# A graph layer of gathers and one-hot sums on one core: VectorE's edge loop split in two, the first 84 bodies with other steps in another order

## The chip, the cores and the metric

The kernel runs on one core of one Trainium2 chip. The metric is the device time in microseconds of one execution; shown are the median and the spread of three runs, and the time of one more run that was taken with the hardware profiler.

## The reference, cut to what matters

A pre-normalised graph layer on 12,500 nodes with 160 features each (64 scalars and 32 vectors of 3) and 200,000 edges that are sorted by their destination:

```python
h = jnp.maximum(_layernorm(x), 0.0)
x1s, x1v = ...                                   # linear maps of h, gated by node scalars
weight = silu(edge_length_embedded @ W_fc1) @ W_fc2      # 192 per edge: w0, w1 (64), w2, w3 (32)
gs, gv = x1s[edge_src], x1v[edge_src]                    # the gather
mid0a = w0 * gs * e_s
mid0b = w3 * (einsum('euc,ec->eu', gv, e_v) / sqrt(3))   # a sum over the 3 components
mid1a = w1[:, :, None] * gs[:, :, None] * e_v[:, None, :]
mid1b = w2[:, :, None] * gv * e_s[:, :, None]
agg = segment_sum(edge_feat, edge_dst) / 4               # 384 features a node
out = x + C_S * (self maps of h) + C_X * (maps of agg, gated by node scalars)
```

Every array is float32, and the whole is computed, nothing left out.

## The kernel before, in words

**Before the edges.** The nodes are normalised and mapped in 98 windows of 128 (L570 to L691 on VectorE, L786 to L816 on TensorE). The mapped rows go to a table x1 in device memory, 640 bytes a row, and the self part stays on the chip in `nodes`. This takes the first 118 us or so.

**The edges.** The 200,704 padded edges are 1568 tiles of 128. Two tiles are a pair, two pairs a quad, and a body of every engine's loop has two quads (`BQ`), so 4 pairs or 8 tiles; there are 196 bodies and 784 pairs. All buffers of a pair are rings of `BP` = 4 pairs: the gathered rows `G`, the weights `wts`, the products `prod` and the one-hot matrices `hot` (the last three are shown as "work" in the trace).

For one pair the engines do this:

- SyncE (L333 to L342) loads indices, edge attributes and lengths.
- GpSimd (L388 to L405) takes one credit of `g_free` and issues two indirect DMAs (L402), one a tile. Each gathers 128 rows of x1 into `G`, and its end counts up `gathered`.
- TensorE computes the edge weights three pairs ahead: `first_maps` (L825, through the helper's L818) once in 4 pairs, `second_map` (L836) for each. Its own in-order work on pair n is: second map of pair n+3, wait for `prod_ready`, then two `tile_sum` (L916), a product of each tile's one-hot matrix with its 384 edge features, added up in PSUM.
- ScalarE (`scale`, L475) takes `w_ready` and one credit of `wts_free`, and writes the weights times the edge attributes with 8 activations; once in two pairs it computes the Silu (L450).
- VectorE (`pair`, L733) waits for both gathers and for `wts_ready`, and then issues six instructions: `dot` (L739), the vector products (L740), the scalar products of the two tiles (L745, twice; the second gives back `g_free`), the sum of `dot` over the 3 components (L749, a TENSOR_REDUCE, gives `prod_ready`), and after a credit of `prod_free` the one-hot matrices of the next pair's two tiles in one TENSOR_TENSOR (`make_hot`, L730, gives `wts_free`).

**Windows.** As the edges are sorted, a tile mostly adds to the window of the tile before it. Where the next window begins, VectorE makes one more one-hot matrix (`hotx`, L701) and finishes an earlier window's output (L710 to L717), ScalarE moves the sums (L483, L487), and TensorE carries, turns and mixes them (L870, L889, L879). A word a quad, read from `row`, tells each engine how many windows begin. There are 98 windows over the 784 pairs: few where many edges go to few nodes, at the start, and more later.

**What sets the order.** Nothing is scheduled by a tool. Each engine has its program as written, a loop over the bodies (`quads`, L233), and the engines meet only in counting semaphores. `take` (L222) waits for n and subtracts n; its waits are shown in the trace as L224. The credits at the start are `BP` for `g_free` (L325), `BP` - 1 for `wts_free` (L464, and one more from the first `make_hot`, L777) and `BP` - 1 for `prod_free` (L695).

## Time and profile before

| | us |
|---|---|
| median of 3 runs | 2219.72 (2218.79 to 2226.14) |
| the profiled execution | 2218.67 |
| its span, first to last instruction | 2216.9 |
| TensorE busy | 2120.2 (96%) |
| ScalarE busy | 1846.5 (83%) |
| VectorE busy | 1740.7 (79%) |
| GpSimd busy | 1596.1 (72%) |

How to read it: a share of busy time counts the time in which at least one instruction of the engine runs. A matmul's end is modelled, and back-to-back matmuls overlap, so 96% is not TensorE at its peak. GpSimd's row counts the indirect DMAs (the building of their descriptors), and neither what the engine does between two of them nor the transfer itself, which starts behind it. The idle time before a group, with its releaser, stands in its row after the second bar. "issue" is time in which the engine waited for nothing that the profile shows, and "POOLq L224" a wait whose last part was GpSimd's own sequencer at line 224.

### The profile page before, as it was taken

The page shows a single profiled execution, that of the slowest core. Times are in us where ns is not written, and L with a number is a line of the kernel's source. Part 1 is how long each engine was busy: PE and PEld are TensorE (multiplying, and loading weights), DVE is VectorE, ACT ScalarE, POOL GpSimd, SP SyncE. Part 2 cuts the span into 40 slices and gives each one's busy share as a digit, 9 for nine tenths or more (in the row PEclk, how much of TensorE's full clock was granted, in tenths as well). Part 3 has the DMA queues.
Part 4 walks back from the last instruction along what each step waited for, and adds up shares of the span by engine and source line. Part 5 has one row for each costly group of instructions (what it writes and reads, how often), then busy time and mean ns, then how long its engine had stood idle before and what let it go on. Part 6 is the DMA issues. An engine that isn't in the chain of part 4 may idle for free. (4 is left out here: it accounts for less than half of the span.)

```text
span 2216.9 us, 65251 instructions
## 1 busy us (share of the span) xinstructions
PE 2120.2 (96%) x9843; PEld 1465.5 (66%) x9844; DVE 1740.7 (79%) x5511; ACT 1846.5 (83%) x7080; POOL 1596.1 (72%) x1595
## 2 busy tenths in 40 slices
PE   7989999999999999999999999999999999999998
PEld 7966665666666666666666666666666666666676
DVE  8957777777777777777778888787888888888887
ACT  5878888888888888888888888888888888888886
POOL 1057777777777777777777777777777777777774
PEclk9989999999999999999999999999999999999999
DMA  6522322233333333333333333333333333333333
GB/s 185 158 70 68 69 68 69 68 69 71 71 71 74 73 74 74 74 74 79 74 77 74 77 78 77 80 77 78 77 79 79 80 81 77 83 81 76 81 81 65
DMA packets 252613, 176.76 MB, mean 80 GB/s; under 512 B 147565, under 2 KB 223062, under 8 KB 252590
## 3 DMA queue, kind: packets, MB, share of 16 engines
q0 software_dynamic: 75792, 129.45, 23.8%
q1 hardware_dynamic: 147936, 30.87, 7.0%
q10 hardware_dynamic: 28862, 16.16, 2.5%
q8 instruction: 11, 0.18, 0.0%
q14 instruction: 12, 0.10, 0.0%
HBM read 160.24 MB, written 16.05 MB: 80 GB/s over the span
## 5 line engine op out<-in xcount | busy, mean ns | idle before, releaser
L402 POOL DMA_INDIRECT G<-x_table,idx x1568 | 1586.3, 1012 | 532.3 <-issue 388.6
L475 ACT ACTIVATE work<-bank_b,attr 128x96 f32<-128x96 f32 x6272 | 1511.5, 392 | 323.1 <-ACTq L224 297.8
L916 PE MATMUL bank_c<-work 128*128 128x384 f32 x3136 | 1184.6, 498 | 34.2 <-PEq L224 21.3
L916 PEld LDWEIGHTS bank_c<-work 128*128 128x128 f32 x3136 | 548.3, 190 | 344.2 <-issue 162.4
L836 PEld LDWEIGHTS bank_b<-wfc,hid 128*128 128x128 f32 x3148 | 545.2, 190 | 234.9 <-issue 83.6
L836 PE MATMUL bank_b<-wfc,hid 128*128 128x192 f32 x3148 | 647.0, 328 | 21.1 <-PEq L224 21.1
L745 DVE TENSOR_TENSOR work<-work,G 128x256 f32<-128x256 f32 x1568 | 594.0, 420 | 0.0
L739 DVE TENSOR_TENSOR dot<-G,work 128x192 f32<-128x192 f32 x784 | 280.0, 357 | 374.6 <-DVEq L224 321.8
L730 DVE TENSOR_TENSOR work<-iota_f,rel 128x256 f32<-128x256 f32 x785 | 327.9, 418 | 23.3 <-DVEq L224 21.8
L749 DVE TENSOR_REDUCE work<-dot 128x64 f32<-128x192 f32 x784 | 286.1, 365 | 0.0
L740 DVE TENSOR_TENSOR work<-G,work 128x192 f32<-128x192 f32 x784 | 277.0, 353 | 0.0
L450 ACT ACTIVATE hid<-bank_a 128x512 f32<-128x512 f32 x394 | 275.0, 698 | 0.0
L818 PE MATMUL bank_a<-lens,wfc 64*128 64x256 f32 (+1 forms) x1574 | 225.6, 403 | 11.5 <-PEq L224 9.5
L818 PEld LDWEIGHTS bank_a<-lens,wfc 64*128 64x128 f32 x1574 | 140.1, 186 | 64.7 <-issue 58.3
L879 PEld LDWEIGHTS bank_o<-fold,aggT 128*128 128x128 f32 x588 | 85.5, 190 | 52.9 <-issue 45.3
L879 PE MATMUL bank_o<-fold,aggT 128*128 128x128 f32 (+1 forms) x588 | 96.3, 300 | 8.5 <-PEq L224 6.8
L870 PE MATMUL bank_c<-work,hotx 128*128 128x384 f32 x194 | 78.9, 488 | 1.1 <-PEq L224 1.1
L801 PE MATMUL bank_c<-wn,work 128*128 128x128 f32 (+1 forms) x588 | 79.5, 273 | 0.0
L801 PEld LDWEIGHTS bank_c<-wn,work 128*128 128x128 f32 x588 | 76.5, 199 | 0.4 <-ACT work L427 0.3
L791 PE MATMUL bank_b<-ident,work 128*128 128x128 f32 x294 | 51.2, 286 | 15.7 <-DVE work L597 15.7
L483 ACT COPY aggT<-bank_t 128x384 f32<-128x384 f32 x98 | 56.7, 578 | 7.3 <-ACTq L224 7.3
L487 ACT COPY agg<-bank_c 128x384 f32 (+1 forms) x98 | 58.9, 601 | 0.0
(88 smaller groups left out, 532.7 us busy)
## 6 DMA issues: line engine op xcount, KB each, us to landing
G<-x_table,idx POOLq DMA_INDIRECT x1568
lens<-in_len_T SPq DMA_DIRECT2D x396, 20.0 KB
xw<-in_x ACTq DMA_DIRECT2D x98, 80.0 KB
out<-outs ACTq DMA_DIRECT2D x97, 80.0 KB
xin<-in_x SPq DMA_DIRECT2D x13, 560.0 KB, 5.7
x_table<-nodes SPq DMA_DIRECT2D x13, 560.0 KB, 3.4
idx<-in_src_q SPq DMA_DIRECT2D x396, 2.0 KB
attr<-in_attr_q SPq DMA_DIRECT2D x394, 8.0 KB
```

The lines of the kernel that those rows point to most:

```text
L402: pool.indirect_dma_start(out=G[:, n, j, :], out_offset=None, in_=x1, in_offset=bass.IndirectOffsetOnAxis(ap=idx[:, s, h * 2 + j:h * 2 + j ...
L450: nc.scalar.activation(hid[:, s, :], bank_a[s][:], ACT.Silu).then_inc(hid_ready, 1)
L475: op = nc.scalar.activation(wts[:, r, j, c, :], bank_b[h][:, col:col + MID], ACT.Copy, scale=attr[:, s, 2 * h + j, c:c + 1])
L730: return nc.vector.tensor_tensor(hot[:, n], iota_f[:].unsqueeze(1).to_broadcast([P, 2, P]), rel[:, cols].unsqueeze(2).to_broadcast([P, 2, ...
L739: nc.vector.tensor_tensor(dot[:, h], gv, wts[:, n, :, 1:4, S:MID], ALU.mult).then_inc(dot_done, 1)
L740: op = nc.vector.tensor_tensor(prod[:, n, :, 1:4, S:MID], gv, wts[:, n, :, 0:1, S:MID].to_broadcast([P, 2, 3, V]), ALU.mult)
L745: op = nc.vector.tensor_tensor(prod[:, n, j, :, 0:S], wts[:, n, j, :, 0:S], G[:, n, j, 0:S].unsqueeze(1).to_broadcast([P, 4, S]), ALU.mult)
L749: nc.vector.tensor_reduce(prod[:, n, :, 0, S:MID], dot[:, h].rearrange("p j c u -> p j u c"), AX.X, ALU.add).then_inc(prod_ready, 1)
L818: return nc.tensor.matmul(bank_a[s][:, a:z], wfc1[h:h + HALF, :], lens[h:h + HALF, a:z], start=True, stop=True, skip_group_check=True)
L836: op = nc.tensor.matmul(bank_b[h][:, 2 * MID * j:2 * MID * (j + 1)], hid[:, s, P * (2 * h + j):P * (2 * h + j + 1)], wfc2[:], start=True, ...
L879: op = nc.tensor.matmul(to[:, :, f:f + width], aggT[:, P * c:P * (c + 1)], fold[:, at:at + 2 * width], start=c == 0, stop=True, skip_group ...
L916: op = nc.tensor.matmul(bank_c[:, bass.ds(q, 1), 0:FEAT].rearrange("p o f -> p (o f)"), hot[:, n, j, :], prod[:, n, j].rearrange("p c f -> ...
```

## The change

VectorE's loop over the bodies becomes two loops that run one after the other: bodies 0 to 83 (`EARLY` = 84, 336 pairs) with a new `spread_pair`, and bodies 84 to 195 with `pair` as it was. In `spread_pair`

- the one-hot matrices of the next pair are two TENSOR_SCALAR of 128 x 128 with one per-partition scalar (`make_hot_tile`), where one TENSOR_TENSOR of 128 x 256 was. The first stands behind `dot`, the second at the end of the pair;
- the TENSOR_REDUCE stands behind the vector products and ahead of the scalar products, where it was behind them;
- `g_free` is given by the first one-hot tile, and so frees the rows of the pair before; the credit at the start is `BP` - 1, and a drain between the two loops gives the missing one;
- `wts_free` is given by the last scalar product and not by the one-hot (the credit at the start is `BP` on ScalarE, and the first `make_hot` gives none);
- `prod_ready` is given by the second one-hot tile and not by the reduce;
- `prod_free` is taken behind `dot` and not behind the reduce.

No other engine's loop changes.

```diff
--- before.py
+++ after.py
@@ -30,6 +30,8 @@
 TILES = QUADS * QT
 BT = BQ * QT
 BP = BT // 2
+EARLY = 84
 AHEAD = 4
 EP = TILES * P
@@ -230,7 +232,7 @@
             eng.wait_ge(row_loaded, 16)
             return eng.value_load(row[0:1, 2 * QUADS:2 * QUADS + 1], min_val=1, max_val=NB)
-        def quads(eng, table, quad, between):
+        def quads(eng, table, quad, between, early=None, turn=None):
@@ -245,21 +247,28 @@
             def window():
                 return eng.snap(win, min_val=0, max_val=NB - 1)
+            def body(g, one):
+                for s in range(BQ):
+                    def fetch():
+                        eng.reg_load(words[(s + 1) % BQ],
+                                     row[0:1, bass.ds(g * BQ + (table * QUADS + s + 1), 1)])
+                    one(s, g, eng.snap(words[s]), enter, window, fetch)
             with eng.Fori(0, reps) as rep:
                 eng.reg_load(words[0], row[0:1, table * QUADS:table * QUADS + 1])
                 with eng.If(rep > 0):
                     between(enter)
                     eng.nop()
-                eng.addr_align(BLOCK, max_nops=4)
-                with eng.Fori(0, BODIES) as g:
-                    for s in range(BQ):
-                        def fetch():
-                            eng.reg_load(words[(s + 1) % BQ],
-                                         row[0:1, bass.ds(g * BQ + (table * QUADS + s + 1), 1)])
-                        quad(s, g, eng.snap(words[s]), enter, window, fetch)
+                loops = [(0, BODIES, quad)] if early is None else [(0, EARLY, early), (EARLY, BODIES, quad)]
+                for first, end, one in loops:
+                    if first:
+                        turn()
+                    eng.addr_align(BLOCK, max_nops=4)
+                    with eng.Fori(first, end) as g:
+                        body(g, one)
         def field(eng, value, j):
@@ -322,7 +331,7 @@
             for k in range(2):
                 sp.wait_ge(x1_stored[k], 16 * (NCH // 2 + k))
-            sp.sem_inc(g_free, BP)
+            sp.sem_inc(g_free, BP - 1)
             reps = passes(sp)
             sp.wait_ge(len_mapped, 1)
@@ -389,7 +398,7 @@
                 with pool.If(rep > 0):
                     take(pool, g_free, BP)
                     pool.inc_swdge_sem(gathered, [16 * BODIES] * BT, mode="sub")
-                    pool.sem_inc(g_free, BP)
+                    pool.sem_inc(g_free, BP - 1)
                     pool.nop()
                 pool.addr_align(64, max_nops=4)
                 with pool.Fori(0, QUADS // LQ):
@@ -461,7 +470,7 @@
             nc.scalar.activation(fold[96:128, 0:192], bank_o[96:128, 0:192], ACT.Copy)
             nc.scalar.activation(fold[:, 192:448], bank_o[:, 192:448], ACT.Copy).then_inc(fold_done, 1)
-            act.sem_inc(wts_free, BP - 1)
+            act.sem_inc(wts_free, BP)
             act.sem_inc(out_stored, 16)
             act.sem_inc(xw_loaded, 16)
@@ -729,6 +738,34 @@
             def make_hot(n, cols):
                 return nc.vector.tensor_tensor(hot[:, n], iota_f[:].unsqueeze(1).to_broadcast([P, 2, P]),
                                                rel[:, cols].unsqueeze(2).to_broadcast([P, 2, P]), ALU.is_equal)
+            def make_hot_tile(n, j, col):
+                return nc.vector.tensor_scalar(hot[:, n, j, :], iota_f[:], rel[:, col], None, ALU.is_equal)
+            def spread_pair(s, h, g, round_):
+                n = s * 2 + h
+                ahead = (n + 1) % BP
+                for j in range(2):
+                    dve.wait_ge(gathered[n * 2 + j], round_)
+                take(dve, wts_ready)
+                gv = G[:, n, :, S:D].rearrange("p j (c u) -> p j c u", c=3)
+                nc.vector.tensor_tensor(dot[:, h], gv, wts[:, n, :, 1:4, S:MID], ALU.mult).then_inc(dot_done, 1)
+                take(dve, prod_free)
+                make_hot_tile(ahead, 0, bass.ds(g * BT + (n * 2 + 2), 1)).then_inc(g_free, 1)
+                op = nc.vector.tensor_tensor(prod[:, n, :, 1:4, S:MID], gv,
+                                             wts[:, n, :, 0:1, S:MID].to_broadcast([P, 2, 3, V]), ALU.mult)
+                if h:
+                    op.then_inc(idx_free, 1)
+                take(dve, dot_done)
+                nc.vector.tensor_reduce(prod[:, n, :, 0, S:MID], dot[:, h].rearrange("p j c u -> p j u c"),
+                                        AX.X, ALU.add)
+                for j in range(2):
+                    op = nc.vector.tensor_tensor(prod[:, n, j, :, 0:S], wts[:, n, j, :, 0:S],
+                                                 G[:, n, j, 0:S].unsqueeze(1).to_broadcast([P, 4, S]), ALU.mult)
+                op.then_inc(wts_free, 1)
+                make_hot_tile(ahead, 1, bass.ds(g * BT + (n * 2 + 3), 1)).then_inc(prod_ready, 1)
             def pair(s, h, g, round_):
                 n = s * 2 + h
@@ -751,10 +788,10 @@
                 take(dve, prod_free)
                 make_hot((n + 1) % BP, bass.ds(g * BT + (n * 2 + 2), 2)).then_inc(wts_free, 1)
-            def quad(s, g, word, enter, window, fetch):
+            def quad_of(one, s, g, word, enter, window, fetch):
                 round_ = dve.snap(g * 16 + 16).with_bounds(min_val=16, max_val=16 * BODIES)
                 for h in range(2):
-                    pair(s, h, g, round_)
+                    one(s, h, g, round_)
                     if h == 0:
                         fetch()
                     two = dve.snap((word >> (2 * FIELD * h)) & ((1 << 2 * FIELD) - 1))
@@ -774,8 +811,17 @@
                 entered(enter(), slice(TILES - 1, TILES), slice(NB, NB + 1))
             take(dve, prod_free)
-            make_hot(0, slice(0, 2)).then_inc(wts_free, 1)
-            quads(dve, 0, quad, between)
+            make_hot(0, slice(0, 2))
+            def quad(*a):
+                quad_of(pair, *a)
+            def spread_quad(*a):
+                quad_of(spread_pair, *a)
+            def last_rows_free():
+                dve.drain().then_inc(g_free, 1)
+            quads(dve, 0, quad, between, spread_quad, last_rows_free)
             for k in range(NB, NB + 4):
                 output(k - 4, k % 2)
```

What moves on VectorE, in the order in which the instructions stand. "work" is `prod` or `hot`, "waits" names the semaphores that the instruction waits for (each after a `take` or a wait in the code), and an ISA row is address arithmetic of the engine's sequencer. Before, the first pair of a body, from the loop's head on:

```order
L739 TENSOR_TENSOR dot<-G,work 128x192 [waits gathered1,wts_ready,gathered0]
L740 TENSOR_TENSOR work<-G,work 128x2x3x32
L745 TENSOR_TENSOR work<-work,G 128x4x64 x2
L749 TENSOR_REDUCE work<-dot 128x2x32 [waits dot_done]
L730 ISA [waits prod_free]
L730 TENSOR_TENSOR work<-iota_f,rel 128x256
```

Of the change, the last pair of an early body (the other three have the same seven instructions):

```order
L754 TENSOR_TENSOR dot<-G,work 128x192 [waits gathered7,wts_ready,gathered6]
L743 ISA [waits prod_free]
L743 TENSOR_SCALAR work<-iota_f,rel 128x128
L757 TENSOR_TENSOR work<-G,work 128x2x3x32
L762 TENSOR_REDUCE work<-dot 128x2x32 [waits dot_done]
L765 TENSOR_TENSOR work<-work,G 128x4x64 x2
L743 ISA
L743 TENSOR_SCALAR work<-iota_f,rel 128x128
```

The wait for `prod_free` stands one instruction behind `dot` and not four, the TENSOR_REDUCE has three instructions in front of it and not four, and the two scalar products and a one-hot tile stand between it and the end of the pair.

The second place is the seam of the two loops on VectorE, behind the last instructions of an early body:

```order
L270 REGISTER_ALU
L270 COMPARE_AND_BRANCH
L269 ISA
L270 UNCONDITIONAL_BRANCH
L270 ISA
L776 TENSOR_TENSOR dot<-G,work 128x192 [waits gathered1,wts_ready,gathered0]
```

The loop's branch stands there a second time. From L776 on the rows are those of the kernel before, with other line numbers.

## Rows read from the trace of the kernel before

**Rows 1.** Groups of instructions from 144.2 to 1004.2 us (busy us, mean ns | idle before)

```profile
L402 POOL DMA_INDIRECT G<-x_table,idx x657 | 661.1, 1006 | 200.2 <-issue 169.1 <-POOLq L224 31.1
...
L749 DVE TENSOR_REDUCE work<-dot 128x64 f32<-128x192 f32 x329 | 120.2, 365 | 0.0
```

**Rows 2.** Waits of GpSimd from 144.2 to 1004.2 us

```profile
POOL G L402 <- issue: 169.1, 555, 0.3
POOL G L402 <- POOLq L224: 31.1, 102, 0.3
```

**Rows 3.** One line, L402, over the whole program (duration ns min/median/max)

```profile
L402 POOL DMA_INDIRECT G<-x_table,idx x1568: 940/947/2202, 118.6 to 2195.4; - x196
```

**Rows 4.** Groups of instructions from 1004.2 to 2195.5 us

```profile
L402 POOL DMA_INDIRECT G<-x_table,idx x896 | 910.6, 1016 | 281.9 <-issue 216.8 <-POOLq L224 64.9 <-DVE work L745 0.3
```

**Rows 5.** TensorE alone, timeline of four pairs and one window late in the program

```profile
2040.67 1.45 PE L916 MATMUL bank_c<-work 128*128 128x384 f32 x4
...
2042.61 1.45 PE L916 MATMUL bank_c<-work 128*128 128x384 f32 x4
...
2045.71 1.56 PE L916 MATMUL bank_c<-work 128*128 128x384 f32 x4
...
2049.50 1.45 PE L916 MATMUL bank_c<-work 128*128 128x384 f32 x4
```

**Rows 6.** VectorE and GpSimd, timeline of one pair in the early stretch (start us, us, engine)

```profile
297.04 0.95 POOL L402 DMA_INDIRECT G<-x_table,idx  x1 [0.31 <-issue]
297.32 0.36 DVE L739 TENSOR_TENSOR dot<-G,work 128x192 f32<-128x192 f32 x1 [0.79 <-DVEq L224]
...
297.87 0.76 DVE L745 TENSOR_TENSOR work<-work,G 128x256 f32<-128x256 f32 x2
...
298.29 1.15 POOL L402 DMA_INDIRECT G<-x_table,idx  x1 [0.30 <-issue]
...
298.54 0.37 DVE L749 TENSOR_REDUCE work<-dot 128x64 f32<-128x192 f32 x1
...
298.83 0.41 DVE L730 TENSOR_TENSOR work<-iota_f,rel 128x256 f32<-128x256 f32 x1
...
299.84 0.36 DVE L739 TENSOR_TENSOR dot<-G,work 128x192 f32<-128x192 f32 x1 [0.60 <-DMA G<-x_table,idx]
```

**Rows 7.** Timeline, three further gathers, each with what VectorE starts beside it

```profile
342.57 0.98 POOL L402 DMA_INDIRECT G<-x_table,idx  x1 [0.30 <-issue]
342.64 0.37 DVE L749 TENSOR_REDUCE work<-dot 128x64 f32<-128x192 f32 x1
...
343.20 0.42 DVE L730 TENSOR_TENSOR work<-iota_f,rel 128x256 f32<-128x256 f32 x1 [0.19 <-DVEq L224]
...
548.95 1.51 POOL L402 DMA_INDIRECT G<-x_table,idx  x1 [0.30 <-issue]
...
549.56 0.36 DVE L749 TENSOR_REDUCE work<-dot 128x64 f32<-128x192 f32 x1
...
1004.15 0.98 POOL L402 DMA_INDIRECT G<-x_table,idx  x1 [0.30 <-issue]
```

**Rows 8.** Timeline, a gather beside a one-hot of a window entry (L701), no reduce near

```profile
2178.89 0.95 POOL L402 DMA_INDIRECT G<-x_table,idx  x1 [0.31 <-issue]
...
2179.16 0.35 DVE L701 TENSOR_SCALAR hotx<-iota_f,dst_i,nb 128x128 f32<-128x128 f32 x1 [1.01 <-DVEq L224]
```

**Rows 9.** Groups of VectorE instructions, shapes apart: operations with per-partition scalars

```profile
L701 DVE TENSOR_SCALAR hotx<-iota_f,dst_i,nb 128x128 f32<-128x128 f32 x97 | 33.9, 349 | 23.6 <-issue 12.3 <-DVEq L224 11.1
...
L658 DVE TENSOR_SCALAR mm<-mm,flag 128x13 f32<-128x13 f32 x1 | 0.2, 234 | 0.1
```

**Rows 10.** Timeline, the first gathers and the first pair

```profile
118.57 1.04 POOL L402 DMA_INDIRECT G<-x_table,idx  x1 [40.72 <-POOLq L224]
...
126.20 0.95 POOL L402 DMA_INDIRECT G<-x_table,idx  x1 [0.30 <-issue]
126.86 0.36 DVE L739 TENSOR_TENSOR dot<-G,work 128x192 f32<-128x192 f32 x1 [10.69 <-DVEq L224]
```

## The prediction

> **What bounds the kernel now.** I split the span where the change splits the work: the first 84 bodies are 672 gathers, and counted in the timeline the 673rd starts at 1004.15 us. I read the groups of instructions of that stretch first [rows 1]. A gather occupies GpSimd for 1006 ns on average, with 200.2 / 657 = 0.305 us of idle time ahead of each: together 1.311 us, 2.62 us a pair, and 672 of them give 881 us, which is the whole stretch (118.6 to 1004.15 us). The list of GpSimd's waits then tells whether these 0.305 us are waits for anybody: no entry is longer than 0.3 us, and each is 0.30 us on average [rows 2]. So GpSimd never waits for a buffer there. It is the bound of the early stretch, and the other engines follow it.
>
> What could a faster VectorE give then? Nothing by itself. But the length of a gather is not fixed. Half of all last 0.947 us or less, the shortest 0.940 [rows 3], against the mean of 1.006. Above a floor of 0.945 us the early stretch thus holds 672 x 0.061 = 41 us. Behind it the mean is 1016 ns with 0.315 of idle time [rows 4], and the change touches nothing there.
>
> TensorE has room early. Back to back, its work on a pair starts 1.94 us after the one before, 3.10 us where the first maps lie between, and 3.79 us with a window [rows 5]. Four pairs are 3 x 1.94 + 3.10 = 8.92 us, 2.23 a pair, and a window adds 1.85 us. Early: 336 x 2.23 + 17 windows (counted) x 1.85 = 781 us, against 881 for GpSimd now and 672 x 1.25 = 840 at the floor.
>
> **What stretches a gather.** The timeline of one pair shows it [rows 6]. The gather at 297.04 lasts 0.95 us, with `dot` and products beside it. The next, at 298.29, lasts 1.15; in it start a scalar product, the TENSOR_REDUCE at offset 0.25 and the one-hot at 0.54. Three more [rows 7]: reduce at offset 0.07, gather 0.98 us; reduce at 0.61, gather 1.51 us; and in the first the one-hot starts 0.56 us behind the reduce, not 0.29 as usual, yet the gather takes what others with that offset take. Over all gathers of the timeline the rule reads: from 0.06 to 0.33 us of offset the length grows one for one, from 0.95 to 1.22 (the points 0.07 and 0.25 lie on that line); about 0.38 it is 0.95 again; from there to 0.58 it grows once more, at about 0.6 it jumps to 1.5, and where the reduce starts between two gathers it is 0.95. That is how a short step inside the gather looks that can't go on while the reduce runs. I take the reduce as the cause: a gather with `dot` and products beside it takes 0.95, and a one-hot that starts later changes nothing.
>
> The Trainium skill says otherwise ("SBUF — State Buffer", Who interferes with whom): VectorE and GpSimd share a pair of ports under an exclusive lock, `tensor_reduce` on this chip "never contends", and the ones that do are copies and TENSOR_SCALAR in a two-port mode. On the reduce the trace disagrees (1.15 and 0.98 against 0.95 us); on TENSOR_SCALAR see below. By the page alone the change removes no contender and adds two a pair, so the sum below would be a loss.
>
> **The change, step by step, in the early loop.**
>
> *The reduce is moved.* What sets VectorE's phase is the gather: the second gather of a pair ends at 297.99 and `dot` of the pair starts at 299.84, 1.85 us later, released by that DMA [rows 6]. Now the reduce starts 1.22 us behind `dot`, so 3.07 behind the end of the gather. Undisturbed, GpSimd starts its next gathers 0.305, 1.555 and 2.805 us behind that end: the reduce falls 0.26 us into the third. As the stretched gathers start the later ones later, it settles near 0.15 to 0.2, which costs the 0.11 to 0.12 us a pair that I find (2 x 0.061). After the change `dot` (0.28 us from start to start), a one-hot tile and the vector products (0.27) stand ahead of it. The reduce then starts about 0.82 behind `dot`, 2.67 behind the gather's end: 0.13 us before the third gather starts, and 0.17 behind the end of the second at 2.50. That is in the gap, where it costs nothing. Its cover is 0.15 us on either side; a tile that takes 0.1 us more or less doesn't leave it.
>
> How much of the 41 us goes? Not all. Behind a window VectorE is late and catches up, and the reduce sweeps over all offsets. Of the 41 us I find 12 in the 8 gathers behind each of the 17 early window entries (added up from the timeline), and 29 in all the others. I take the 29 as gone and the 12 as kept. Bounds: all 41 gone, or none.
>
> *The one-hots.* One TENSOR_TENSOR of 0.42 us becomes two TENSOR_SCALAR. The nearest rows: 0.234 us for 13 columns with one scalar, 0.349 for 128 columns with two [rows 9]. A tile thus takes 0.23 to 0.35, some 0.27 from start to start, and a pair 2 x 0.27 - 0.34 = 0.2 us more. VectorE idles 0.60 us ahead of `dot` [rows 6]; with a period of 2.50 instead of 2.62 there are still 0.3 left of it. On the path: 0. Without that cover it would be 336 x 0.2 = 67 us. Do the tiles stretch gathers? The nearest row is the window's TENSOR_SCALAR: at offset 0.27, with no reduce near, the gather takes 0.95 [rows 8]. I counted eleven such entries at offsets of 0.11 to 0.27 and fifteen at 0.61 to 0.74, and none of these gathers is longer than the reduce before or behind the one-hot explains. I price the tiles at 0; the upper bound is a rival.
>
> *The semaphores.* `g_free` for a pair's rows comes with the next pair's first tile, about 3.1 us behind `dot` instead of 1.2. GpSimd wants these rows four pairs later, 10 us behind its first gather of the pair; `dot` stands at 2.2 + 1.85 = 4.05, so 2.9 us of room remain where 4.7 were. It hides a late VectorE of up to about 4.7 us behind a gather's end; window entries reach 3.9 early (the largest that I found). Cost 0. The wait for `prod_free` stands 1.2 us earlier, and behind it now queue the products and the reduce; it needs TensorE's first tile of two pairs before, and `prod_ready` of that pair lies 2 x 2.50 + 0.28 - 2.05 = 3.2 us ahead of it, against TensorE's 1.94 us for a whole pair. `prod_ready` comes about 0.45 us later (2.05 instead of 1.6 behind `dot`): TensorE starts later by that, and with 2.23 of 2.50 us a pair it holds the pace. `wts_free` comes a little earlier, for ScalarE, which is three pairs ahead.
>
> *The start.* With one credit less the fourth pair's gather, at 126.20 us now, waits for the first pair's first tile. `dot` starts at 126.86 [rows 10], the tile ends about 0.6 later, at 127.45: +1.3 us, once. A drain and a branch at the seam: under 0.2 us, beside a gather.
>
> **Sum.** -29 + 1.3 = -27.7 us. The profiled execution took 2218.67 us, 1.8 more than its span and 1.05 less than the median of 2219.72. The last 112 bodies have the same work, the same start and so the same length. 2218.67 - 27.7 = 2191.
>
> **The rivals.**
>
> *A. The tiles block gathers (slower).* Each would hold what GpSimd needs, as the reduce does. For it: it is a mechanism of this kernel for one of VectorE's operations. Against it: rows 8. The first tile starts 0.28 behind `dot`, which is offset 0.58 of the second gather, next to the reduce's 1.51 us. If a tile costs what a reduce costs now, 0.12 us, two of them less the reduce are +0.12 x 336 = +41 us: 2260. At offset 0.6 and 0.57 us each pair it would be far more, 2370. It decides as soon as a tile costs over 0.06 us on average. This is also the rule of the page above.
>
> *B. The phase is not what I worked out,* or the cause is a product beside the reduce and moves with it. Then the stretching goes on at some other offset: 2212 to 2222. For it: the offsets come from one pair's rows, and spread over all offsets a reduce would cost about as much as now. Against it: the room of 0.15 us on both sides.
>
> *C. The later `prod_ready` makes the chain over TensorE and ScalarE late* where windows lie close, near body 84 (0.1 window a pair, 2.23 + 0.2 = 2.43 us against the floor of 2.50), and GpSimd then waits for `g_free`. That eats a third to two thirds of the gain: 2200 to 2210. Against it: on average TensorE still has 59 us of room.
>
> **How the numbers follow.** The forecast has 0.73, its own range 2179 (all 41 us gone) to 2200. A has 0.08, B 0.11, C 0.08. About 0.3% (6.7 us) is what a measurement of this kernel can tell from no change. Faster: the forecast, C and a little of B, 0.82. Same: most of B, 0.09. Slower: A and a rest of B, 0.09. The range takes in the forecast and C and leaves out A and most of B: 2177 to 2212.
>
> **What would show it.** Early, the mean gather falls from 1006 to 965 ns or less, its idle time stays 0.305 us, and a pair takes 2.54 to 2.55 us; the reduce starts between gathers; the seam lies near 976 us; the late groups keep 1016 ns. I am wrong if gathers of 0.95 us are still the minority while the reduce lies between them (then it isn't the cause), if gathers with a tile at 0.1 to 0.6 us of offset are long (A), or if GpSimd shows waits over 0.3 us early (C).

## The result and the profile after

| | before | after |
|---|---|---|
| median | 2222.17 us (2216.66 to 2226.14, 7 runs) | 2205.06 us (2199.33 to 2211.23, 7 runs) |
| ratio | | 0.9927 [0.9912, 0.9941] |
| profiled execution, its span | 2218.67, 2216.9 | 2209.14, 2207.3 |

The change gains 17.1 us, 0.7%. The forecast was 27.7. The groups of GpSimd first, for the early and the late stretch of the changed kernel (line, operation, count; then busy us and mean ns of one; then idle time before them with what ended it); its gathers are at L411, and they answer to [rows 1] and [rows 4]:

```profile
L411 POOL DMA_INDIRECT G<-x_table,idx x656 | 636.7, 971 | 201.6 <-issue 103.1 <-POOLq L226 96.8 <-DVE work L743 1.8
...
L411 POOL DMA_INDIRECT G<-x_table,idx x896 | 916.4, 1023 | 283.9 <-issue 211.9 <-POOLq L226 72.0
```

The early mean fell from 1006 to 971 ns (965 or less was forecast), and the idle time ahead of a gather is 201.6 / 656 = 0.307 us, as before but for one wait. The late mean is 1023 where it was 1016. GpSimd's waits in the early stretch (total us, count, the longest), which answer to [rows 2]:

```profile
POOL G L411 <- issue: 103.1, 338, 0.4
POOL G L411 <- POOLq L226: 96.8, 317, 0.5
POOL G L411 <- DVE work L743: 1.8, 1, 1.8
```

One real wait stands there, 1.8 us for a `g_free` that now comes with the first one-hot tile. The timeline shows the start, which answers to [rows 10], and one early pair, which answers to [rows 6] (start us, length, engine and line; in brackets the idle time before it):

```profile
124.41 0.94 POOL L411 DMA_INDIRECT G<-x_table,idx  x1 [0.30 <-issue]
...
127.54 0.36 DVE L754 TENSOR_TENSOR dot<-G,work 128x192 f32<-128x192 f32 x1 [11.89 <-DVEq L226]
...
127.81 0.28 DVE L743 TENSOR_SCALAR work<-iota_f,rel 128x128 f32<-128x128 f32 x1
...
128.89 0.94 POOL L411 DMA_INDIRECT G<-x_table,idx  x1 [3.53 <-POOLq L226]
...
139.26 0.29 DVE L743 TENSOR_SCALAR work<-iota_f,rel 128x128 f32<-128x128 f32 x1 [7.17 <-DVEq L226]
...
140.33 0.94 POOL L411 DMA_INDIRECT G<-x_table,idx  x1 [6.75 <-POOLq L226]
...
299.62 0.95 POOL L411 DMA_INDIRECT G<-x_table,idx  x1 [0.30 <-issue]
...
299.93 0.36 DVE L754 TENSOR_TENSOR dot<-G,work 128x192 f32<-128x192 f32 x1 [0.53 <-DVEq L226]
300.29 0.32 DVE L743 TENSOR_SCALAR work<-iota_f,rel 128x128 f32<-128x128 f32 x1
300.49 0.35 DVE L757 TENSOR_TENSOR work<-G,work 128x192 f32<-128x192 f32 x1
300.76 0.37 DVE L762 TENSOR_REDUCE work<-dot 128x64 f32<-128x192 f32 x1
300.87 0.95 POOL L411 DMA_INDIRECT G<-x_table,idx  x1 [0.30 <-POOLq L226]
301.05 0.75 DVE L765 TENSOR_TENSOR work<-work,G 128x256 f32<-128x256 f32 x2
...
301.72 0.28 DVE L743 TENSOR_SCALAR work<-iota_f,rel 128x128 f32<-128x128 f32 x1
...
302.12 0.94 POOL L411 DMA_INDIRECT G<-x_table,idx  x1 [0.30 <-issue]
...
302.46 0.36 DVE L754 TENSOR_TENSOR dot<-G,work 128x192 f32<-128x192 f32 x1 [0.47 <-DVEq L226]
```

In the pair, the reduce (300.76) starts between two gathers, as forecast, but it ends behind the start of the next one at 300.87, and that gather takes 0.95 us. The reduce starts 0.83 us behind `dot` there; over the early stretch the median is 0.74 us, and in about a quarter of the pairs it is 0.83 or more. At the start, the first tile is done at 128.09, and the fourth pair's gather starts at 128.89, after 3.53 us of idle time. A third reading, all tiles of L743 (min, median and max of the duration in ns):

```profile
L743 DVE TENSOR_SCALAR work<-iota_f,rel x672: 271/285/532, 127.8 to 991.7; 128x128 f32<-128x128 f32 x168
```

A tile takes 285 ns, inside the 234 to 349 of [rows 9]; from the start of one to the start of the next instruction it is 0.20 us, not the 0.27 of the prediction.

For the comparisons below the gathers are split into three parts by their number: 1 to 16, 17 to 672, and the 896 late ones. "Excess" is the sum over a part's gathers of the length above the floor of 0.945 us. "Behind windows" are the 8 gathers behind each of the 17 early window entries. These figures are added up over all gathers of each trace:

| us | first 16 | early stretch | early excess: behind windows / all others | late stretch | late excess |
|---|---|---|---|---|---|
| before | 25.6 | 860.0 | 11.8 / 28.3 | 1191.3 | 63.9 |
| after | 30.3 | 838.3 | 12.4 / 4.4 | 1199.0 | 69.7 |
| difference | +4.7 | -21.7 | +0.6 / -23.9 | +7.7 | +5.8 |

With -0.5 us ahead of the first gather and +0.3 behind the last these make, but for rounding, the -9.5 between the two profiled executions. The late +7.7 is in code that didn't change, and it didn't come again: in `change_again`, the same kernel profiled a second time, the three parts differ from before by +3.8, -20.9 and +0.2 us, -16.9 together, and the two ends by +3.2.

### The profile page after: what moved, and what is told of

Its sections match the earlier page's. It is cut to its first block and busy times, and to the rows that moved or that the text cites. A ratio compares the mean times of both kernels' runs of the same rounds, so it can differ in the third digit from the quotient of the medians.

```text
span 2207.3 us, 65926 instructions
## 1 busy us (share of the span) xinstructions
PE 2130.9 (97%) x9843; PEld 1459.8 (66%) x9844; DVE 1765.0 (80%) x5847; ACT 1848.1 (84%) x7080; POOL 1578.7 (72%) x1595
## 5 line engine op out<-in xcount | busy, mean ns | idle before, releaser
L411 POOL DMA_INDIRECT G<-x_table,idx x1568 | 1568.9, 1001 | 540.5 <-issue 317.7
L776 DVE TENSOR_TENSOR dot<-G,work 128x192 f32<-128x192 f32 x448 | 159.8, 357 | 170.3 <-DVEq L226 154.7
L743 DVE TENSOR_SCALAR work<-iota_f,rel 128x128 f32<-128x128 f32 x672 | 217.9, 324 | 15.3 <-DVEq L226 14.4
L739 DVE TENSOR_TENSOR work<-iota_f,rel 128x256 f32<-128x256 f32 x449 | 189.1, 421 | 16.7 <-DVEq L226 16.1
```

Of the source, the lines that this page charges most:

```text
L411: pool.indirect_dma_start(out=G[:, n, j, :], out_offset=None, in_=x1, in_offset=bass.IndirectOffsetOnAxis(ap=idx[:, s, h * 2 + j:h * 2 + j ...
L739: return nc.vector.tensor_tensor(hot[:, n], iota_f[:].unsqueeze(1).to_broadcast([P, 2, P]), rel[:, cols].unsqueeze(2).to_broadcast([P, 2, ...
L743: return nc.vector.tensor_scalar(hot[:, n, j, :], iota_f[:], rel[:, col], None, ALU.is_equal)
```

## The experiments

Two theories, called R and P in the expectations. R is that of the prediction: a gather is held while a TENSOR_REDUCE runs. P came from the traces of before and after: a gather's request, some 0.04 us behind its start, is held while VectorE runs a TENSOR_TENSOR with both inputs in SBUF (the on-chip memory of all these buffers; PSUM is the one in which TensorE adds up), and a reduce is a hole in which the gather gets through. Each gather (those behind 150 us) is put down to what VectorE ran 0.04 us after the gather's start. The last 0.07 us of an instruction's shown length are not counted, as the next one starts in them:

| VectorE runs | before: gathers, excess us | after: gathers, excess us |
|---|---|---|
| scalar products | 566, 91.4 | 347, 65.5 |
| vector products | 92, 4.3 | 101, 11.0 |
| `dot` | 73, 3.8 | 67, 5.5 |
| one-hot TENSOR_TENSOR | 123, 2.7 | 114, 3.0 |
| sums of a window's output, TENSOR_TENSOR | 35, 0.6 | 33, 0.4 |
| TENSOR_REDUCE | 63, 0.1 | 268, 0.0 |
| TENSOR_SCALAR (one-hot tiles L743) | none | 19, 0.2 |
| TENSOR_SCALAR (one-hots of windows) | 29, 0.5 | 35, 0.6 |
| SCALAR_TENSOR_TENSOR, one input in PSUM | 41, 0.0 | 35, 0.0 |
| nothing | 525, 0.2 | 531, 0.2 |

Nearly all excess sits on gathers that start under a TENSOR_TENSOR. The 268 that start under a reduce have none. `dot`, the vector products and the one-hots show little because most of their gathers come in the instruction's first 0.08 us: in before 181 of 288 do, and 179 of these aren't lengthened. The scalar products hold nearly all: of the 28.3 us that before has early outside the windows' surroundings, 27.4 sit on the 216 gathers that start under the second one. The length follows it too. Where the second scalar product starts 0.30 us ahead of an early gather the median is 947 ns, at 0.24 us 998, at 0.16 us 1077, at 0.08 us 1158, at 0.04 us 1199, and where it starts with the gather 947: that gather gets its turn between the two. One starts 0.335 us after the other, so a gather gets its turn when the running one ends.

**No reduce at all.** In `sum_two_adds`, before's kernel with the reduce written as two additions:

```diff
-                nc.vector.tensor_reduce(prod[:, n, :, 0, S:MID], dot...).then_inc(prod_ready, 1)
+                nc.vector.tensor_tensor(part[:, h], dot[:, h, :, 0, :], dot[:, h, :, 1, :], ALU.add).then_inc(dot_done, 1)
+                take(dve, dot_done)
+                nc.vector.tensor_tensor(prod[:, n, :, 0, S:MID], part[:, h], dot[:, h, :, 2, :],
+                                        ALU.add).then_inc(prod_ready, 1)
```

> The kernel before, with the TENSOR_REDUCE of every pair replaced by two TENSOR_TENSOR additions in the same place (no TENSOR_REDUCE is left in the edge loop). Theory R (on record with the prediction): the TENSOR_REDUCE stretches the gathers. Then no gather is stretched any more: the mean falls from 1006 ns early and 1016 late to about 950 in both, and the time falls by 60 us or more. Theory P (a new one, from the changed kernel's trace): a gather can't begin while VectorE runs a TENSOR_TENSOR with both inputs in SBUF, and waits for its end; the TENSOR_REDUCE is harmless, and the gather's first 0.04 us count. Then this kernel still starts its gathers inside the second scalar product, the early mean stays between 1000 and 1020 ns, and the time is that of the kernel before within 10 us, more likely a little longer, since two more TENSOR_TENSOR lie about.

Measured: 1.1566 [1.1541, 1.1591]. It has no reduce, and its early gathers are still stretched, 994 ns on average, 26.5 us outside the windows' surroundings where before has 28.3. One of them in its timeline:

```profile
306.23 0.35 DVE L741 TENSOR_TENSOR work<-G,work 128x192 f32<-128x192 f32 x1
...
306.50 0.75 DVE L746 TENSOR_TENSOR work<-work,G 128x256 f32<-128x256 f32 x2
306.53 1.21 POOL L403 DMA_INDIRECT G<-x_table,idx  x1 [0.30 <-issue]
...
307.17 0.22 DVE L750 TENSOR_TENSOR part<-dot 128x64 f32<-128x64 f32 x1
...
307.54 0.23 DVE L752 TENSOR_TENSOR work<-part,dot 128x64 f32<-128x64 f32 x1
```

The gather at 306.53 starts 0.03 us behind the first scalar product and takes 1.21 us, 0.265 more than the floor; the first scalar product ends at 306.50 + 0.335 = 306.84, which is 0.27 behind the request at 306.57. That refutes R: stretched gathers need no reduce. P had the mean at 1000 to 1020 ns, 6 too high, and the time within 10 us of before; it is 347 us slower. The time itself shows something else: the added wait stands between two short instructions, `dot` is now preceded by 0.56 us of VectorE's own sequencer, and an early pair takes 2.83 us, where one of before takes 2.58 (medians). GpSimd then waits for VectorE. This cost was in no theory.

**The reduce at other places.** All three have the early loop alone changed. `sum_first` has `dot`, vector products, reduce, both scalar products; `sum_between` puts the reduce between the two scalar products. Both keep the one-hot as one TENSOR_TENSOR at the end, and in both the first scalar product gives `g_free` for the pair before, the second one `prod_ready`, and `prod_free` is taken ahead of the one-hot as in before:

```diff
 sum_between, against the change's spread_pair
-                make_hot_tile(ahead, 0, ...).then_inc(g_free, 1)
                 op = nc.vector.tensor_tensor(prod[:, n, :, 1:4, S:MID], ...)
+                nc.vector.tensor_tensor(prod[:, n, 0, :, 0:S], wts[:, n, 0, :, 0:S], ...).then_inc(g_free, 1)
                 take(dve, dot_done)
                 nc.vector.tensor_reduce(...)
-                for j in range(2):
-                    op = nc.vector.tensor_tensor(prod[:, n, j, :, 0:S], ...)
+                nc.vector.tensor_tensor(prod[:, n, 1, :, 0:S], wts[:, n, 1, :, 0:S], ...).then_inc(prod_ready, 1)
...
```

> Early loop alone: dot, vector products, TENSOR_REDUCE, both scalar products, one TENSOR_TENSOR for both one-hots at the end (as before). g_free is given by the next pair's first scalar product, prod_ready by the second scalar product. No TENSOR_SCALAR tiles. The reduce starts 0.55 us behind dot, 2.40 behind the gather's end. Theory R: that is offset 0.85 of the second gather, which the reduce stretches by 0.1 us: early mean 995 to 1000 ns. Theory P: the third gather starts 0.995 us behind dot (2.845 - 1.85) plus what the two before were stretched, and that is inside the first scalar product (0.84 to 1.17): it waits 0.09 us a pair, early mean 990 ns. Both: 5 to 12 us faster than before, so less than the change, which shows that the sum's move alone doesn't give the gain.

> Early loop alone: dot, vector products, first scalar product, TENSOR_REDUCE, second scalar product, one TENSOR_TENSOR for both one-hots at the end. No TENSOR_SCALAR tiles, and so six instructions a pair as before. The reduce runs from 0.885 to 1.17 us behind dot. Theory P: the third gather's start at 0.995 lies in the middle of it, with 0.11 us before and 0.18 behind, so the early excess goes as in the change or better (5 us or less outside the windows): 15 to 22 us faster than before, 0 to 5 faster than the change. Theory R: the reduce starts 0.07 us before the third gather, where it costs nothing either: the same.

Measured: `sum_first` 1.0018 [1.0007, 1.0030], early excess outside the windows' surroundings 31.0 us, mean 1003 ns; `sum_between` 0.9907 [0.9886, 0.9929], 2.0 us, mean 966 ns. Both theories had `sum_first` 5 to 12 us faster than before, and it is 4.4 slower: P named the scalar product that holds, and gave its mean too low (990 ns). For the request that matters, the third gather's after the end of the pair's last one (0.995 us behind `dot`, 2.845 less the 1.85 of the prediction), the first leaves a scalar product running and the second has the reduce, from 0.88 to 1.17 behind `dot`. `sum_between` takes the gain of the change without its tiles.

**The tiles alone.** `tiles_only` is the change with the reduce put back behind both scalar products:

```diff
-                take(dve, dot_done)
-                nc.vector.tensor_reduce(...)
                 for j in range(2):
                     op = nc.vector.tensor_tensor(prod[:, n, j, :, 0:S], ...)
+                take(dve, dot_done)
+                nc.vector.tensor_reduce(...)
                 ...
```

> The change with its TENSOR_REDUCE put back behind both scalar products (tiles, semaphores, credits and the two loops as in the change). Theory P: the first scalar product now runs from 0.74 to 1.08 us behind dot, and the third gather's start at 0.995 plus the stretch of the one before falls in it: x = 0.08 - x, 0.04 us a pair, so about 13 us of excess outside the windows, between the 29 of before and the 5 of the change. Time: 5 to 12 us below before, 5 to 12 above the change. Theory R (the reduce stretches): it starts 1.41 behind dot, offset 0.45 of the third gather, 0.07 us a pair, 24 us.

Measured: 1.0063 [1.0041, 1.0085], 31.2 us outside the windows' surroundings, mean 1016 ns. So the place of the reduce is the gain, and the tiles alone have none. P missed here in size and in sign: it gave 0.04 us a pair, 13 us, and a time 5 to 12 us below before, and the time is 10.8 above; R's 24 us was nearer. But the excess sits where P puts it: 12.6 us on gathers that start under the first scalar product and 18.2 under the second, none under a reduce or a tile. P had reckoned with one fixed offset; where the request comes a little late it falls into the second scalar product's first moments, and that costs up to 0.29 us.

**All bodies.** `spread_all` runs the change's pair in all 196 bodies, `between_all` that of `sum_between`:

```diff
-                loops = [(0, BODIES, quad)] if early is None else [(0, EARLY, early), (EARLY, BODIES, quad)]
+                loops = [(0, BODIES, quad if early is None else early)]
```

> The change with its new pair in all 196 bodies, one loop. Theory P: late in the program VectorE runs late behind the windows, so the gathers start at any place of its pair. What counts then is how much of a pair is covered by TENSOR_TENSOR: 0.28 + 0.27 + 0.67 + 0.36 before, 0.28 + 0.27 + 0.67 now, so the late excess falls by a fifth, 10 us or so; against it stands a prod_ready that comes 0.45 us later where TensorE is nearly the bound. Between 10 us faster and 15 us slower than the change. Theory R: one reduce a pair as before, late mean unchanged, and only the later prod_ready acts: 0 to 15 us slower than the change.

> The pair of sum_between (dot, vector products, scalar product, TENSOR_REDUCE, scalar product, one TENSOR_TENSOR for the one-hots) in all 196 bodies, one loop. Theory P: early as sum_between (3 us of excess outside the windows). Late VectorE runs late behind windows and the gathers start at any place of the pair; where it follows the gathers the hole helps, elsewhere not: late excess between 55 and 75 us, as in all kernels so far (64 to 75). Time within 8 us of sum_between.

Measured: 0.9992 [0.9979, 1.0005] and 0.9999 [0.9989, 1.0009]. Early they gain as the others do (835.3 and 837.4 us for the early stretch). Late they give it back: 1209.4 and 1210.6 us, where before has 1191.3. In `spread_all` the idle time ahead of the 896 late gathers is 25 us above 0.305 apiece, where before has 9 (281.9 less 273.3, [rows 4]), and the excess is about as before (66.0, where P had it fall by a fifth). The late `g_free` alone hardly explains these 16 us: in `between_all` it comes later still (0.88 us behind `dot` for 0.48), and that idle time is 12.5 us above. `spread_all` alone takes `prod_free` right behind `dot`. VectorE's waits for it in the late stretch (total us, count, the longest), before and in `spread_all`:

```profile
DVE work L730 <- DVEq L224: 8.2, 14, 0.9
...
DVE work L745 <- DVEq L226: 87.5, 78, 1.7
```

That makes this wait the likelier cause, perhaps with the later `prod_ready` of the same pair behind it; no run changes either alone. In `between_all` the excess is 79.7 (55 to 75 was expected, and a time within 8 us of `sum_between`, which by the ratios it misses by some 20): in its order five TENSOR_TENSORs stand in a row, and 31 gathers that start under the second scalar product take 1.44 to 1.45 us more than the floor.

**Both ideas together.** `between_tiles_all` changes `pair` itself, in one loop, with the credits of before: the reduce between the scalar products, and one-hot tiles at the end, of which the first gives `g_free` of its own pair; the tiles, and no one-hot TENSOR_TENSOR, now stand between the second scalar product and the next `dot`.

```diff
-                for j in range(2):
-                    op = nc.vector.tensor_tensor(prod[:, n, j, :, 0:S], ...)
-                op.then_inc(g_free, 1)
+                nc.vector.tensor_tensor(prod[:, n, 0, :, 0:S], wts[:, n, 0, :, 0:S], ...)
                 take(dve, dot_done)
-                nc.vector.tensor_reduce(...).then_inc(prod_ready, 1)
+                nc.vector.tensor_reduce(...)
+                nc.vector.tensor_tensor(prod[:, n, 1, :, 0:S], wts[:, n, 1, :, 0:S], ...).then_inc(prod_ready, 1)
                 take(dve, prod_free)
-                make_hot((n + 1) % BP, bass.ds(g * BT + (n * 2 + 2), 2)).then_inc(wts_free, 1)
+                make_hot_tile((n + 1) % BP, 0, bass.ds(g * BT + (n * 2 + 2), 1)).then_inc(g_free, 1)
+                make_hot_tile((n + 1) % BP, 1, bass.ds(g * BT + (n * 2 + 3), 1)).then_inc(wts_free, 1)
```

> All 196 bodies, one loop: dot, vector products, scalar product, TENSOR_REDUCE, scalar product (prod_ready), one-hot tile (g_free), one-hot tile (wts_free); every semaphore for its own pair, so no credit is taken away at the start. Theory P: the hole is where sum_between has it, so 3 to 5 us of excess outside the windows early; the start costs nothing (gathers 1 to 16 in 25.6 us as before, not 29 to 30); late the one-hots no longer block, which were 0.36 us of the 1.6 us a pair that block: late excess falls from 64 to 75 us to 50 to 60. Together 25 to 45 us below before, the fastest so far.

Measured: 0.9815 [0.9797, 0.9834], 2175.24 us. The same groups as above, early and late:

```profile
L402 POOL DMA_INDIRECT G<-x_table,idx x656 | 628.1, 958 | 199.9 <-issue 110.0 <-POOLq L224 89.9
...
L402 POOL DMA_INDIRECT G<-x_table,idx x896 | 893.3, 997 | 286.7 <-issue 196.0 <-POOLq L224 90.2 <-DVE work L734 0.6
```

Early 958 ns, with the excess behind windows halved too (6.0 us, others 2.2); late 997 ns and an excess of 46.6, under the 50 to 60 expected. The first 16 gathers take 26.3 us, and 27.6 in a second execution, for the 25.6 expected. It beats both kernels: before has 2218.35 us beside it and the change 2199.10.

P had one thing wrong in it, that tiles don't hold gathers. Of the 63 gathers that start under the second of its two tiles, 51 are over 60 ns longer than the floor; the median of the 63 is 93 ns, and together they have 7.5 us of excess. One of them, with nothing on VectorE behind the tiles until the next `dot`:

```profile
1420.37 0.47 DVE L734 TENSOR_SCALAR work<-iota_f,rel 128x128 f32<-128x128 f32 x2
1420.62 1.04 POOL L402 DMA_INDIRECT G<-x_table,idx  x1 [0.30 <-issue]
1421.21 0.36 DVE L742 TENSOR_TENSOR dot<-G,work 128x192 f32<-128x192 f32 x1 [0.36 <-DVEq L224]
```

The second tile starts 0.20 us behind the first, at 1420.57, and another 0.20 us later it is through, at 1420.77; the request is at 1420.66, and the wait of 0.11 is near the 0.095 us that this gather is longer. So a TENSOR_SCALAR holds a gather too, by its own shorter length.

The kernel was run once more, beside the same pair in the early loop alone (`between_tiles_84`: its pair as `spread_pair` of the change's two loops, credits as before):

> The same kernel as between_tiles_all, once more with more rounds: ratio to before between 0.979 and 0.984.

> The pair of between_tiles_all in the first 84 bodies alone, the pair of before in the rest (two loops as in the change, full credits). Theory P: early as in between_tiles_all (828 us for gathers 17 to 672 against 860 before), late as before (1189 to 1194 us): 28 to 34 us below before. The rest of what between_tiles_all gains, 8 to 14 us, is then the late part's.

Measured: 0.9808 [0.9792, 0.9823] again, and 0.9871 [0.9851, 0.9891], 27.8 us below before: 827.8 us early and 1193.5 late. By the stretches of its trace `between_tiles_all` gains 32 us early (828.0 for 860.0) and 12.6 late (1178.7 for 1191.3), in bodies that the change leaves alone.

**The change once more,** unaltered, for the late part:

> The change itself once more, to see how much of the late stretch's length (704.4 + 494.6 us against 696.5 + 494.8 before) comes back: if the late excess (69.7 us against 63.9) is chance, it differs by several us from the first profile; if it comes from the change, it is again about 6 us above before. Time: 0.991 to 0.994 of before.

Measured: 0.9914 [0.9894, 0.9934]. Late excesses with the same late code lie between 63.9 and 75.5 us over seven traces. The stretches are 1190.3 to 1199.0 us long. The +7.7 above is of that kind.

**Two reduces.** `sum_twice_2` runs before's reduce twice, the first into a spare tile that nothing reads:

```diff
-                nc.vector.tensor_reduce(prod[:, n, :, 0, S:MID], dot...).then_inc(prod_ready, 1)
+                for to in (spare[:, h], prod[:, n, :, 0, S:MID]):
+                    op = nc.vector.tensor_reduce(to, dot..., AX.X, ALU.add)
+                op.then_inc(prod_ready, 1)
```

> The kernel before with one TENSOR_REDUCE more a pair, ahead of the one that was there, with the same input and a spare tensor as output (784 reduces more, their result not used). Theory R: a reduce stretches the gather it lies in; with twice the time under a reduce the early mean of a gather rises from 1006 ns to 1030 or more. Theory P: the reduce blocks nothing, and the third gather's start still lies in the second scalar product (x = 0.225 - x, 0.11 us a pair): early mean 1004 to 1010 ns, excess outside the windows 26 to 32 us, and the early stretch as long as before within 5 us, as VectorE has 0.6 us a pair to spare. Late a pair takes VectorE 0.29 us more, so the whole may be up to 30 us slower.

Measured: 1.0414 [1.0396, 1.0432], early mean 1038 ns. By this mean alone R would have won (1030 or more), and neither theory had the 90.6 us. The gathers themselves decide. The timeline, one early pair and two gathers behind a window:

```profile
301.21 0.95 POOL L403 DMA_INDIRECT G<-x_table,idx  x1 [0.30 <-issue]
301.22 0.37 DVE L751 TENSOR_REDUCE spare<-dot 128x64 f32<-128x192 f32 x1
301.51 0.36 DVE L751 TENSOR_REDUCE work<-dot 128x64 f32<-128x192 f32 x1
...
549.28 0.35 DVE L741 TENSOR_TENSOR work<-G,work 128x192 f32<-128x192 f32 x1
549.36 1.75 POOL L403 DMA_INDIRECT G<-x_table,idx  x1 [0.30 <-issue]
549.55 0.75 DVE L746 TENSOR_TENSOR work<-work,G 128x256 f32<-128x256 f32 x2
...
550.22 0.36 DVE L751 TENSOR_REDUCE spare<-dot 128x64 f32<-128x192 f32 x1
...
551.38 0.35 DVE L741 TENSOR_TENSOR work<-G,work 128x192 f32<-128x192 f32 x1
551.42 1.80 POOL L403 DMA_INDIRECT G<-x_table,idx  x1 [0.30 <-issue]
```

The gather at 301.21 has both reduces inside, at offsets of 0.01 and 0.30, and takes 0.95 us: where R wants a stretch most there is none. Over the whole early stretch the 47 gathers that start under a reduce have no excess. Outside the windows' surroundings the excess is 31.2 us, as P has it. P missed the mean (it gave 1004 to 1010 ns) and the time for gathers like the two others: 30 of them hold 24.5 us early, and 138 some 110 us late. The one at 549.36 starts 0.08 us behind the vector products and isn't let in at their end (549.55), nor between the scalar products, but at the end of the second, 549.55 + 2 x 0.335 = 550.22: 0.82 us behind the request at 549.40, and 0.945 + 0.82 = 1.765 against 1.75 measured. For the one at 551.42 the same sum gives 1.805 against 1.80. In before most requests at this place got through at the vector products' end. What decides whether a request gets in between two TENSOR_TENSORs or waits for the whole row isn't settled.

## Why the prediction was partly right

The time lies inside the range, the sign is right, and the cause is wrong.

- **"I take the reduce as the cause": this step failed.** The reduce holds no gather: 331 gathers of the two traces start under one, with 0.1 us of excess together. The cause is the products, above all the second scalar product, under which 27.4 of before's 28.3 us sit (early, outside the windows' surroundings). It is half of rival B ("the cause is a product beside the reduce and moves with it"), which had 0.11. The reduce stands at a fixed 0.33 us behind the second scalar product's start, so that every offset of the reduce was also one of the products, and [rows 6, 7] fit either. The sentence that should have warned is my own: at 0.38 us of offset the gather was short again, though the reduce was still inside it. Under R that had to be "a short step inside the gather", an invention; under P it is the request falling between the two scalar products.
- **"The reduce falls in the gap, where it costs nothing" was right in its effect and wrong in its reason.** The reduce does start in the gap. In most pairs it starts 0.74 us behind `dot`, not 0.82, as a tile holds up the next instruction for 0.20 us and not 0.27. What counts is that it lies over the third gather's request: there it keeps the products out. It covers 0.74 to 1.03 us behind `dot`, the request comes at 0.995, and so the cover has 0.035 us to spare on one side, not the 0.15 that I gave it. I take that as the reason why 4.4 us are left (3.2 of them under the first scalar product) where `sum_between`, with the request in the middle of the reduce, leaves 2.0. That the time came out near is luck: the place that should have kept the reduce off the gathers happened to be the one that puts it over their request.
- **"29 gone, 12 kept": -23.9 and +0.6.** The term was mis-sized by 5, for the reason above.
- **The start, "+1.3 us": mis-sized.** It costs 4.7 and 3.8 us in two profiles. The wait for the first tile is there twice, once at 128.89, where 0.8 us pass between the tile's end and the gather, and once at 140.33, where 6.75 us of idle time stand for 5.45. The price took in the first wait alone, with no time between the release and the gather, and a `dot` as early as before; it came at 127.54 for 126.86.
- **"The semaphores: cost 0".** One early wait of 1.8 us. Behind body 84 the same pair goes with 16 us more of GpSimd's idle time (`spread_all`), most likely by its early take of `prod_free` (87.5 us of waits for 8.2), and the second loop avoids that.
- **The tiles** took 285 ns and cost nothing on the path: VectorE still idles 0.47 to 0.53 us ahead of `dot`. Rival A is out as a price: 19 gathers start under a tile, with 0.2 us of excess. Its mechanism is real: five of the 19 are 0.02 to 0.06 us longer, and `between_tiles_all` shows tiles that hold gathers by 93 ns.
- **The late part, "the same length":** right within chance, which is up to 9 us from one execution to another.

The terms of the change that the runs show are -23 to -24 (products kept off the requests, outside the windows), +1.5 (a late `g_free`) and +3.8 to +4.7 (the start), together -17 to -19, against -17.1 measured, and -19.3 in `change_again`. The Trainium skill ("SBUF — State Buffer", Who interferes with whom) has both rules that matter. It says that a `tensor_reduce` never contends with GpSimd on this chip; the trace agrees (0.0 us over 268 gathers), and my prediction was wrong to hold a correlation against it. It says too that a VectorE instruction with two SBUF inputs contends with a GpSimd instruction that reads SBUF; the table above agrees. The prediction left that sentence out, and so took copies and TENSOR_SCALARs for the only contenders and the one-hot TENSOR_TENSOR for none. That the held step is the gather's read of its indices is an inference from it, and no run here shows what the gather does at its request. The Trainium skill names TENSOR_SCALAR in the same section as a contender when it runs in a two-port mode: `between_tiles_all` agrees that it contends (51 of 63 gathers), and no run here shows its mode.

## What to carry to other kernels

Where one instruction's length varies, tabulate it by what every other engine runs at a fixed moment of it, for each kind of instruction in turn, before naming a cause; offsets to one instruction of a rigid row say as much for its neighbours. In a kernel that is bound by GpSimd's indirect gathers, put on VectorE a reduce or nothing where gathers start, a TENSOR_SCALAR rather than a longer TENSOR_TENSOR, and break up rows of TENSOR_TENSORs with a reduce. A take or a release that one stretch can move for nothing may be what another waits for: `spread_pair` cost one wait of 1.8 us early, and some 16 us of idle time late.

## What the runs showed of the hardware

- An indirect gather of this size takes GpSimd 0.945 us, and 0.305 us pass before the next. It is lengthened by what runs at one moment, some 0.04 us in: with VectorE idle then, 525 gathers of before have 0.2 us of excess together, whatever starts later. A TENSOR_TENSOR then running lengthens it by its rest: 0.265 us behind a scalar product that has just begun, 0.8 to 0.92 us through a row of three, and 1.45 us through a row of five (`between_all`).
- A TENSOR_SCALAR of 128 columns lengthens it too, by its rest: 93 ns is the median of 63 gathers under the second of two tiles (`between_tiles_all`).
- A TENSOR_REDUCE, and a SCALAR_TENSOR_TENSOR with one input in PSUM, don't lengthen it: 0.1 us over 63 and 0.0 us over 41 gathers of before, and 0.0 us over 268 under a reduce in the change.
- VectorE's own wait between two short instructions of a pair cost far more than the instruction: with two additions of 0.21 and 0.23 us and a wait for a reduce of 0.37, `sum_two_adds` is 347 us slower over 784 pairs, 0.44 us a pair. Ahead of `dot` stand 0.56 us of its sequencer. I read it as branches and register loads that otherwise run ahead of the instructions; no run isolates that.
